# Attention pooling with LayerNorm: GpSimd's rows moved, late tiles loaded in two parts, the tail reordered

### What does this kernel compute?

```python
scores = einsum('bld,d->bl', x, w_att) + b_att[0]
scores = where(arange(L)[None, :] < lengths[:, None], scores, -inf)
attn   = softmax(scores, axis=-1)
pooled = einsum('bld,bl->bd', x, attn)
mu, var = mean(pooled, -1), var(pooled, -1)
out    = (pooled - mu) * rsqrt(var + 1e-5) * ln_gamma + ln_beta
```

### What does the change do?

1. GpSimd's 9 rows of a tile are rows 7 to 15 (in parts of 5 and 4), no longer 3 to 11. In the last tile they stay rows 3 to 8, but in two parts of 3.
2. Tiles 26 to 30 are loaded in two parts (rows 0 to 11, rows 12 to 24); before, only tile 30 was.
3. At the end GpSimd spreads tile 29 before it multiplies tile 31. ScalarE copies the partial sums of tiles 26 and 27 before tile 31's sums, and takes tile 31's exponentials before it copies those of tiles 28 and 29.
4. For the rounds 0 to 2, VectorE no longer centres, scales or normalises. ScalarE keeps their mean and variance; GpSimd adds `eps * z^2`, centres, scales, multiplies by the reciprocal deviation and adds beta, for all three rounds at once, after its last spread. One square root serves the three. ScalarE's queue stores them.
5. `sel` and, for the last round, beta are read by VectorE from PSUM. TensorE's program is written with a tile's sums three steps later (the order of its instructions is the same). A spread waits for one more summed tile than before.

```diff
--- before.py
+++ after.py
@@ -32,11 +32,13 @@
     FIRST_LOADS = ((0, 8), (8, 17), (17, ROWS))
     LOADS = ((0, ROWS),)
+    LATE = 26
     LATE_LOADS = ((0, 12), (12, ROWS))
     LAST_LOADS = ((0, 9), (9, 17), (17, 22), (22, ROWS))
-    POOL_PARTS = ((3, 8), (8, 12))
-    LAST_POOL_PARTS = ((3, 9),)
-    POOL_FIRST, POOL_ROWS = 3, 9
+    POOL_PARTS = ((7, 12), (12, 16))
+    LAST_POOL_PARTS = ((3, 6), (6, 9))
+    POOL_ROWS = 9
     END_SPREADS = ((0, 5), (5, 14), (14, ROWS))
@@ -59,8 +61,10 @@
     def is_last(g, i):
         return isinstance(g, int) and tile(g, i) == LAST
     def is_late(g, i):
-        return isinstance(g, int) and tile(g, i) == LAST - 1
+        return tile(LAST_ROUND - 1 if not isinstance(g, int) else g, i) >= LATE
     def loads_of(g, i):
         return (FIRST_LOADS if is_first(g, i) else LAST_LOADS if is_last(g, i) else
@@ -143,7 +150,7 @@
         vec_ps = psum("vec_ps", [P, 512])
-        w_ps, gamma_ps = vec_ps[:, 0:D], vec_ps[:, D:2 * D]
+        w_ps, sel_ps = vec_ps[:, 0:D], vec_ps[:, D:D + TB]
         penalty = psum("penalty", [P, 2 * 512])[:, :].rearrange("p (t j) -> p t j", t=TILES)[:, :, 0:ROWS]
         partial_ps = [psum(f"partial_ps{k}", [P, 512]) for k in range(2)]
         raw_ps = psum("raw_ps", [P, 512])
@@ -195,22 +202,34 @@
...
         def landed_of(g, i, k):
             if k == 0:
                 return x_landed[i % SLOTS]
-            return (x_first_landed if is_first(g, i) else x_late_landed if is_late(g, i) else x_end_landed)[k - 1]
+            return (x_first_landed[k - 1] if is_first(g, i) else x_end_landed[k - 1] if is_last(g, i) else
+                    x_rest_landed[i % SLOTS])
         def wait_landed(eng, g, i, k):
-            eng.wait_ge(landed_of(g, i, k), 16 * (g + i // SLOTS + 1) if k == 0 else 16)
+            if k == 0:
+                eng.wait_ge(landed_of(g, i, k), 16 * (g + i // SLOTS + 1))
+            elif isinstance(g, int):
+                eng.wait_ge(landed_of(g, i, k), 16)
+            else:
+                eng.wait_ge(landed_of(g, i, k), 16 * (g // (LAST_ROUND - 1) + 1))
         def of_round(buf, g):
             return buf[:, bass.ds(g, 1), :].rearrange("p o d -> p (o d)")
@@ -221,7 +240,7 @@
         def _(sp):
             def load(g, i):
                 s = i % SLOTS
-                for k, (lo, hi) in enumerate(loads_of(g, i)):
+                for k, (lo, hi) in enumerate(loads_of(g, i) if isinstance(g, int) else LOADS):
                     sp.dma_start(xs[s][:, lo:hi, :].rearrange("p j d -> p (j d)"),
                                  x_tiles[tile(g, i), :, lo * D:hi * D]).then_inc(landed_of(g, i, k), 16)
@@ -235,9 +254,7 @@
                 sp.wait_ge(tiles_summed, tile(LAST_ROUND, i) - SLOTS + 1)
                 load(LAST_ROUND, i)
-            sp.wait_ge(result_ready, LAST_ROUND)
-            sp.dma_start(out_rounds[:, 0:LAST_ROUND, :], result[:, 0:LAST_ROUND, :]).then_inc(out_written, 16)
-            sp.wait_ge(result_ready, ROUNDS)
+            sp.wait_ge(end_result_ready, 1)
             sp.dma_start(out_rounds[:, LAST_ROUND, :], result[:, LAST_ROUND, :]).then_inc(out_written, 16)
             sp.wait_ge(out_written, 2 * 16)
@@ -278,7 +295,8 @@
                     if k > waited:
                         wait_landed(pool, g, i, k)
                         waited = k
-                    pool.tensor_tensor(pool_prods[:, i % 2, lo - POOL_FIRST:hi - POOL_FIRST, :],
+                    first = pool_parts_of(g, i)[0][0]
+                    pool.tensor_tensor(pool_prods[:, i % 2, lo - first:hi - first, :],
                                        xs[i % SLOTS][:, lo:hi, :],
                                        w_rep[:, :].unsqueeze(1).to_broadcast([P, hi - lo, D]),
                                        ALU.mult).then_inc(prods_ready, 1)
@@ -286,8 +304,8 @@
             def spread(g, i):
                 b, half = i % BUFS, i % 2
                 pool.wait_ge(probs_ready, tile(g, i) + 1)
-                if since(g, i, BUFS):
-                    pool.wait_ge(tiles_summed, tile(g, i) - BUFS + 1)
+                if since(g, i, BUFS - 1):
+                    pool.wait_ge(tiles_summed, tile(g, i) - BUFS + 2)
                 pool.tensor_tensor(
                     weights[:, b, :, half * TB:(half + 1) * TB],
                     probs[:, b, :].unsqueeze(2).to_broadcast([P, ROWS, TB]),
@@ -300,11 +318,33 @@
                 multiply(g, i)
                 if since(g, i, 3) and not is_last(g, i):
                     spread(g, i - 3)
-                if is_late(g, i) or is_last(g, i):
+                if isinstance(g, int) and tile(g, i) == LAST - 1:
                     spread(g, i - 2)
+                    spread(g, i - 1)
             each_tile(pool, step)
             spread(LAST_ROUND, SLOTS - 2)
+            done = slice(0, LAST_ROUND)
+            def along(v):
+                return v.unsqueeze(2).to_broadcast([P, LAST_ROUND, D])
+            def across(v):
+                return v.unsqueeze(1).to_broadcast([P, LAST_ROUND, D])
+            pool.wait_ge(raw_copied, LAST_ROUND)
+            pool.tensor_tensor(var_eps[:, :], moments_kept[:, done, 1], eps_z2[:, done], ALU.add).then_inc(var_eps_ready, 1)
+            pool.tensor_tensor(centred[:, :, :], raw[:, done, :], along(moments_kept[:, done, 0]),
+                               ALU.subtract).then_inc(centred_ready, 1)
+            pool.wait_ge(centred_ready, 1)
+            pool.tensor_tensor(scaled[:, done, :], centred[:, :, :], across(gamma_rep), ALU.mult).then_inc(scaled_ready, 1)
+            pool.wait_ge(rstd_ready, 1)
+            pool.wait_ge(scaled_ready, 1)
+            pool.tensor_tensor(normed[:, :, :], scaled[:, done, :], along(rstd[:, done]), ALU.mult).then_inc(normed_ready, 1)
+            pool.wait_ge(normed_ready, 1)
+            pool.tensor_tensor(result[:, done, :], normed[:, :, :], across(beta_rep), ALU.add).then_inc(result_ready, 1)
         @block.scalar
         def _(act):
@@ -317,7 +357,7 @@
             act.copy(w_rep[:, :], z_ps[:, 0:D]).then_inc(w_rep_ready, 1)
             def sum_row(g, i, j):
-                prods = pool_prods[:, i % 2, j - POOL_FIRST, :]
+                prods = pool_prods[:, i % 2, j - pool_parts_of(g, i)[0][0], :]
                 done = act.activation(prods, prods, ACT.Copy, accum_out=scores[:, i % BUFS, j:j + 1])
                 if j == pool_parts_of(g, i)[-1][1] - 1:
                     done.then_inc(act_scores, 1)
@@ -335,8 +375,9 @@
                 act.wait_ge(is_pad_ready, 1)
                 act.activation(penalty, is_pad[:, :, :], ACT.Identity, bias=b_rep, scale=MASKED).then_inc(penalty_ready, 1)
-            def copy_raw(g):
-                act.wait_ge(stats_ready, g + 1)
+            def keep_round(g):
+                act.wait_ge(mean_var_ready, g + 1)
+                act.copy(of_round(moments_kept, g), mean_var[:, :]).then_inc(moments_kept_ready, 1)
                 act.copy(of_round(raw, g), raw_ps[:, 0:D]).then_inc(raw_copied, 1)
             def copy_partial(g, i):
@@ -350,6 +391,8 @@
                                scale=LN_EPS ** 0.5).then_inc(eps_z2_ready, 1)
             def step(g, i):
+                if is_last(g, i):
+                    copy_partial(g, i - 5)
                 if since(g, i, BUFS):
                     act.wait_ge(masked_ready, pair_of(g, i) - 1)
                 for n, (lo, hi) in enumerate(pool_parts_of(g, i)):
@@ -370,34 +413,28 @@
                     add_penalty()
                 if since(g, i, SLOTS) and i % SLOTS == 3:
                     square_z(g + i // SLOTS - 1)
-                if since(g, i, SLOTS) and i % SLOTS == 4:
-                    copy_raw(g + i // SLOTS - 1)
+                if since(g, i, SLOTS) and i % SLOTS == 5:
+                    keep_round(g + i // SLOTS - 1)
             each_tile(act, step)
-            copy_partial(LAST_ROUND, SLOTS - 6)
+            exponentials(LAST_ROUND, SLOTS - 1, LAST_PAIR + 1)
             copy_partial(LAST_ROUND, SLOTS - 4)
-            exponentials(LAST_ROUND, SLOTS - 1, LAST_PAIR + 1)
-            def deviation(g):
-                act.wait_ge(eps_z2_ready, g + 1)
-                if g == LAST_ROUND:
-                    act.wait_ge(mean_var_ready, ROUNDS)
-                    variance = mean_var[:, 1:2]
-                else:
-                    act.wait_ge(var_ready, g + 1)
-                    variance = var[:, g:g + 1]
-                act.activation(std[:, g:g + 1], variance, ACT.Sqrt,
-                               bias=eps_z2[:, g:g + 1]).then_inc(std_ready, 1)
-            for g in range(LAST_ROUND):
-                deviation(g)
+            act.wait_ge(var_eps_ready, 1)
+            act.activation(std[:, 0:LAST_ROUND], var_eps[:, :], ACT.Sqrt).then_inc(std_ready, 1)
             square_z(LAST_ROUND)
             copy_partial(LAST_ROUND, SLOTS - 2)
-            deviation(LAST_ROUND)
+            act.wait_ge(eps_z2_ready, ROUNDS)
+            act.wait_ge(mean_var_ready, ROUNDS)
```

(64 more changed lines are left out.)

### What does the profiler show before the change?

The page is one execution under the profiler, slowest core; times in us unless marked ns, Lnnn a source line. Parts: engine busy times, 40 slices in busy tenths (PEclk is TensorE's granted clock), DMA queues, the critical chain, the costliest instruction groups (busy, mean ns, idle before and its releaser), DMA issues.

```text
span 143.8 us, 5804 instructions
## 1 busy us (share of the span) xinstructions
PE 68.2 (47%) x1704; PEld 58.1 (40%) x1704; DVE 125.4 (87%) x1146; ACT 105.3 (73%) x666; POOL 116.8 (81%) x110
## 2 busy tenths in 40 slices
PE   3050005842458544419544446585443445859590
PEld 2020004631447444307444444574333334748570
DVE  1479998969999698899999898999999989999744
ACT  2375676986878488967878787979888787976470
POOL 7617669969999699699999999999999999999200
PEclk9999999999965899995999998579999996599999
DMA  4999999999999999999999999999999999930002
GB/s 105 427 431 424 430 419 435 420 424 420 435 423 413 426 418 430 418 423 427 424 421 427 418 427 431 424 424 431 424 431 420 435 413 413 404 123 3 0 5 73
DMA packets 6088, 52.89 MB, mean 368 GB/s; under 512 B 693, under 2 KB 1336, under 8 KB 2360
## 3 DMA queue, kind: packets, MB, share of 16 engines
q1 hardware_dynamic: 6016, 52.69, 88.0%
q10 hardware_dynamic: 56, 0.00, 0.0%
HBM read 52.43 MB, written 0.26 MB: 367 GB/s over the span
## 4 chain that ended last, share of the span: by engine, by line
DMA 42%; POOL 18%; ACT 11%; issue 10%; DVE 8%; PE 6%; SPq 2%; POOLq 0%; DVEq 0%; ACTq 0%
DMA x_slot<-r_padded_embeddings_dram 42%; POOL pool_prods L281 13%; ACT pool_prods L321 8%; PE partial_ps L428 6%; POOL weights L291 5%; DVE dve_prods L491 5%; SPq L225 2%; ACT probs L330 2%; ACT L390 1%; DVE result L550 1%; DVE scores L491 1%; ACT std L390 0%; DVE stats L533 0%; DVE scaled L540 0%; DVE rstd L545 0%
## 5 line engine op out<-in xcount | busy, mean ns | idle before, releaser
L491 DVE CUSTOM_DVE_ANT_0 dve_prods<-x_slot,vec_ps 128x128 f32<-128x128 f32 x515 | 113.8, 280 | 10.4 <-DMA x_slot<-r_padded_embeddings_dram 9.6
L321 ACT ACTIVATE pool_prods<-pool_prods 128x128 f32<-128x128 f32 x285 | 84.1, 297 | 27.6 <-POOL pool_prods L281 27.6
L281 POOL TENSOR_TENSOR pool_prods<-x_slot,w_rep 128x640 f32<-128x640 f32 (+2 forms) x63 | 88.3, 1423 | 16.3 <-DMA x_slot<-r_padded_embeddings_dram 16.0
L428 PE MATMUL partial_ps<-x_slot,weights 128*32 128x128 f32 x1600 | 63.1, 301 | 62.1 <-POOL weights L291 62.1
L428 PEld LDWEIGHTS partial_ps<-x_slot,weights 128*32 128x32 f32 x1600 | 52.7, 120 | 70.4 <-POOL weights L291 67.2
L321 ACT ACTIVATION_READ_ACCUMULATOR pool_prods<-pool_prods 128x1 f32 x285 | 53.5, 188 | 0.0
L491 DVE DVE_READ_ACCUMULATOR2_ANT scores<- 128x1 f32 x515 | 42.7, 83 | 0.0
L291 POOL TENSOR_TENSOR weights<-probs,sel 128x400 f32<-128x400 f32 x31 | 27.0, 870 | 1.6 <-ACT probs L330 1.5
L330 ACT ACTIVATE probs<-masked,neg_max 128x25 f32<-128x25 f32 x32 | 9.7, 303 | 0.2
L448 PE MATMUL raw_ps<-partial,fold 128*32 128x128 f32 x32 | 7.2, 311 | 2.3 <-ACT partial L345 2.3
L330 ACT ACTIVATION_READ_ACCUMULATOR probs<-masked,neg_max 128x1 f32 x32 | 6.0, 187 | 0.0
(11 more groups left out here) (45 smaller groups left out, 24.7 us busy)
## 6 DMA issues: line engine op xcount, KB each, us to landing
x_slot<-r_padded_embeddings_dram SPq DMA_DIRECT2D x29, 1600.0 KB, 13.7
x_slot<-r_padded_embeddings_dram SPq DMA_DIRECT2D x3, 512.0 KB, 6.0
x_slot<-r_padded_embeddings_dram SPq DMA_DIRECT2D x2, 576.0 KB, 8.2
x_slot<-r_padded_embeddings_dram SPq DMA_DIRECT2D x1, 832.0 KB, 13.4
x_slot<-r_padded_embeddings_dram SPq DMA_DIRECT2D x1, 768.0 KB, 11.7
x_slot<-r_padded_embeddings_dram SPq DMA_DIRECT2D x1, 320.0 KB, 12.5
x_slot<-r_padded_embeddings_dram SPq DMA_DIRECT2D x1, 192.0 KB, 12.5
out_dram<-result SPq DMA_DIRECT2D x1, 192.0 KB, 2.1
```

The lines of the kernel that those rows point to most:

```text
L281: pool.tensor_tensor(pool_prods[:, i % 2, lo - POOL_FIRST:hi - POOL_FIRST, :], xs[i % SLOTS][:, lo:hi, :], w_rep[:, :].unsqueeze(1).to_bro ...
L321: done = act.activation(prods, prods, ACT.Copy, accum_out=scores[:, i % BUFS, j:j + 1])
L428: done = pe.matmul(into[PB * q:PB * (q + 1), 0:D], weights[:, b, j, :], xs[i % SLOTS][:, j, :], start=(m < GROUPS), stop=(m >= 2 * ROWS - ...
L491: done = dve.tensor_tensor_reduce(dve_prods[:, i % 2, n, :], xs[i % SLOTS][:, j, :], w_ps, 1.0, 0.0, ALU.mult, ALU.add, scores[:, i % BUFS ...
```

### What were the times without the change?

| | |
|---|---|
| time, median of 3 runs | 145.5 us (145.37 to 145.86) |
| the profiled execution: time, span | 145.48 us, 143.8 us |
| VectorE (DVE) busy | 125.4 us, 87% |
| GpSimd (POOL) busy | 116.8 us, 81% |
| ScalarE (ACT) busy | 105.3 us, 73% |
| TensorE (PE) busy | 68.2 us, 47% |
| DMA share, 8 to 120 us; 126 to 130 us | 1.00 to 1.01; 0.25 |

### Faster or slower?

Change in run time: -1.1%.

The changed kernel took 143.93 us (median of 4 runs, 143.39 to 144.66) against 145.58 us: 0.9888 of the time before, 95% interval 0.9839 to 0.9938. That is 1.65 us less. The profiled execution took 144.66 us with a span of 141.6 us; before it was 145.48 us and 143.8 us, so the span fell by 2.2 us.

What follows compares the result with a forecast made beforehand. Loads were taken to bound the kernel to about 122 us, VectorE the drain behind them. The terms summed as 145.5 - 1.3 - 0.9 + 0.1 = 143.4 us, range 142.4 to 144.7 us.

Steps and rivals of the forecast that it cites:

- The loads set the pace to 122 us, VectorE the drain.: Whole kernel: loads pace it up to about 122 us, unchanged; VectorE limits the drain behind them, at 0.22 us a score row.
- First term: Drain, tiles 26 to 31: split loads and work taken off VectorE start the last mask 1.3 us earlier, from 134.69 us.
- seven rows scored ahead: Tile 29 in two parts: VectorE scores its first seven rows while the rest lands, 7 x 0.22 = 1.5 us.
- the centring and copy gone from VectorE: Before tile 30: centring and copy leave VectorE's stream, about 0.5 us.
- GpSimd's extra spread: GpSimd gives some time back, as tile 29's spread now comes before tile 31's product; no separate size given.
- Second term: Last exponentials, which started at 136.86 us behind a copy waiting 2.02 us for TensorE, now go first: 0.9 us.
- Third term: Closing work: VectorE's normalisations (0.88 us) mostly hidden, nothing counted; GpSimd's four passes end near the last result, 0.1 us lost.
- the feared way to slower: Drain: tile 31's product slips behind three spreads, four passes and ScalarE's store end last, 146.1 us; chance of slower 0.07.

### Why was the prediction right, and where it was loose?

**The outcome and its main cause.** 143.4 us was forecast, with a range of 142.4 to 144.7 us, and the kernel took 143.93 us. The main cause is two changes that shorten the drain behind the loads: tiles 26 to 29 loaded in two parts, and the exponentials of the last tile (31) taken ahead of a copy of ScalarE's that waits for TensorE, while another copy, which TensorE waits for, is made earlier. With both undone (and SyncE's stores), everything else kept, the kernel took 145.39 us against 145.38 us before the change. With whole loads for tiles 26 to 29 put back alone the kernel took 144.66 us instead of 143.93 us, and tile 31's mask, the first step behind its scores, started 0.95 us later. With ScalarE's old order put back alone it took 144.59 us, and the exponentials started 1.12 us later.

The other parts gain nothing without these two, but some of the gain hangs on them as well: against the changed kernel with SyncE's stores (143.65 us), GpSimd's old rows cost 0.52 us, and the normalisation back on VectorE 0.43 us. No run has the two main changes alone. TensorE's granted clock, a rival that the profiles suggest, isn't the cause: from 120 to 126 us it was 0.50 (the 1.2 GHz level) before and 1.00 (2.4 GHz) after, but also 1.00 with both changes undone, at 145.39 us.

**"The loads set the pace to 122 us, VectorE the drain."** Right for the kernel before: its last mask followed VectorE's own last score. The forecast left out that GpSimd with ScalarE was a close second. Once VectorE's normalisation was gone, the last mask waited 0.21 us for ScalarE, whose sums had waited 0.65 us for GpSimd's products. GpSimd's stream has no wait for a load after 107 us in the changed kernel.

**First term, 1.3 us to the last mask.** It came 1.21 us earlier. The size was right, but its parts were not, and it is partly luck that their sum was. The forecast took seven rows scored ahead (1.5 us) and the centring and copy gone from VectorE (0.5 us), less something for GpSimd's extra spread. What VectorE got from the loads is the waits that went away, 0.30 us at tile 26 and 0.41 us at tile 28: at the end of tile 28's scores it was 0.85 us ahead (122.19 us before, 121.34 us after), not 1.5 us. With the centring gone it was 1.38 us ahead at the next mask (127.57 and 126.19 us), so that part was right, and its own last score ended 1.40 us earlier. The last mask then waited 0.21 us for ScalarE.

The lead builds up tile by tile on GpSimd, because it needs 3.57 us for a tile and whole loads bring one every 3.84 us; splitting the loads takes away a wait of 0.21 to 0.23 us at each tile. With the loads of tiles 26 to 29 whole again and nothing else changed, tile 30's product started at 125.78 us instead of 124.73 us, tile 31's at 131.05 us instead of 130.09 us, and the kernel took 144.66 us. That is also why one split tile, which the kernel before had already, did not do: at 0.27 us a tile, the lead needs several tiles. The extra spread took most of the lead: of 1.13 us at tile 30's product 0.34 us was left at tile 31's. ScalarE's sums still began 1.15 us earlier, 1.12 us behind the start of tile 31's product instead of 1.93 us, as this product is now made in two parts and ScalarE begins on the first. The forecast had no term for that, and no run undoes it alone.

The Trainium skill ("DMA: Bandwidth & Descriptors", section "Why a DMA increments its semaphore by 16 and not by 1") says that a load counts as landed only when all the engines that carry it have written their share. No run here shows this: the traces give the landing of a load as a whole, and not a single engine's share.

**The rows.** The forecast named the seven rows that VectorE can score early, but gave the move of GpSimd's rows no price of its own. With rows 3 to 11 back (and SyncE's stores), VectorE had three rows to score early and thirteen late, stood idle for 0.33 us at tile 30, and the kernel took 144.17 us against 143.65 us: 0.52 us that the sum had no term for.

**Second term, 0.9 us for ScalarE's order.** Tile 31's exponentials stood ready behind a copy that waited 2.02 us for TensorE, and now go first. From the last mask to the exponentials it was 2.17 us and became 1.27 us: 0.90 us. With the old order put back alone the wait of 2.02 us returned and the kernel took 144.59 us.

**Third term, "VectorE's normalisations were hidden, count nothing, allow 0.1 us lost".** This is the step that was mis-sized. From the start of the exponentials to that of the last round's result it took 4.57 us before and 4.39 us after: 0.18 us gained, not 0.1 us lost. With all normalisation back on VectorE, and only the loads, rows and orders changed, the kernel took 144.08 us against 143.65 us for the same stores with the normalisation on GpSimd: about 0.4 us. Part of it is the centring, which the forecast had counted inside the first term: it made the last mask 0.36 us later. The rest was hidden before and no longer is. From tile 31's exponentials to the square roots it took 1.72 us before (136.86 to 138.58 us) and 1.88 us in that kernel (135.19 to 137.07 us), since a copy now stands between them; from the exponentials to the last copy it took 2.67 us before and 2.50 us there. So the three normalisations (0.88 us) now reached beyond the last copy, and the last statistics began 1.09 us behind it instead of 0.76 us: 0.33 us came to stand in the way. GpSimd's four passes took 0.83 to 0.99 us each, as estimated, and ended at 139.01 us, just ahead of the last round's result at 139.49 us; the feared way to slower did not come about, but it was near.

ScalarE's load of the table for the square root, between the exponentials and the roots, took 1.28 us in both kernels. The Trainium skill ("ScalarE activation tables: per-element evaluation and per-set limits", section "What a function is on this engine") gives 1283 ns between functions of different sets; the trace agrees.

**The sum.** The three terms of the forecast gave 2.1 us and the span fell by 2.2 us (1.21 + 0.90 + 0.18 us by the start of the last result). The time fell by 1.65 us, because time minus span, 1.68 us in the profiled execution before, was 1.79, 1.80, 2.55 and 3.06 us in the four runs after. No step of the forecast covered what lies outside the span.

### What carries over to other kernels?

When a stage is paced by loads and the engines behind it are only a little faster (here 3.57 against 3.84 us a tile), loads in parts over the last several tiles let the engines build a lead that shortens the drain; one tile loaded in parts gives only the difference of one tile (0.27 us here). Give each engine rows by when they land, so that none has most of its rows in the late part. In the drain, put an engine's work that others wait for (exponentials with their input ready) ahead of copies that wait for someone else, and make a copy early if another engine's next step stands behind it; then look again at what was hidden, as it may no longer be.

### What did the runs show of the hardware that was not expected?

- Time minus span is not constant. It was 1.70 to 1.80 us in 19 runs of the kernel before, but 2.55 and 3.06 us in two of the four runs of the changed kernel, and 2.07 and 2.50 us in two of four with tiles 26 to 29 loaded whole again. With the store of three rounds back on SyncE's queue it was 1.76 to 1.81 us in four runs, yet another kernel with that store had 2.79 and 3.02 us in two of ten runs. So the queue isn't shown to be the cause; what is stays open.
- Loads in two parts cost the DMA a little (1.7% less was moved in 20 us), and its share doesn't show it. From 100 to 120 us the share was 1.00 or 1.01 in every kernel, but it moved 417 or 418 GB/s in the five with tiles 26 to 30 in two parts and 423 to 425 GB/s in the three with tile 30 alone; from 80 to 100 us all had 425 to 428 GB/s. The last load landed at about 130.3 us after the change and 130.0 us before (its issue plus the time to landing). No engine of the changed kernel waited for it, and the kernel is faster in spite of it.
- Three normalising passes of VectorE over 128 elements (0.88 us together, two operations in each) cost as much as one GpSimd pass over 384 elements (0.83 or 0.99 us, one operation each). Centring and normalising three rounds took GpSimd 3.64 us in four passes and VectorE 0.88 us and three times 0.35 us. Moving it still paid (0.43 us), as GpSimd had no work for a tile left after 133.45 us.
